# Residual rows stored in token order, expert rows added behind them, and the expert tile loop written out

## The chip, the core and the metric

One NeuronCore of a Trainium2 chip runs the whole program. TensorE (PE) multiplies, VectorE (DVE) and ScalarE (ACT) work element by element, GpSimd (POOL) issues the indirect DMAs, and SyncE (SP) issues the plain ones; 16 DMA engines carry the transfers of both. The metric is device time in microseconds; lower is better. The time before is 1905.05 us (median of three runs, 1902.78 to 1910.34).

## What is computed

The input is x, 32 sequences of 512 tokens with 256 channels (16,384 rows). The output is the sum of three things for each token:

```
xn  = layernorm(x)
out = x + mamba(xn) + moe(xn)

mamba(xn): xz = xn @ W_in^T; depthwise conv of 4 taps and silu; a state scan of 64 states
           over the 512 tokens of a sequence; gate with silu(z); @ W_out^T
moe(xn):   sel = argmax(softmax(xn @ gate_w + gate_b))          # one of 8 experts
           y   = xn @ expert_w[sel] + expert_b[sel]
```

x + mamba(xn) is called the residual row below, and y the expert row.

## The kernel before

**The pairs.** The 32 sequences are worked through as 16 pairs (NPAIR). Each engine has its own program for a step; a step does the second half of pair n (scan, gate, output product) while it does the first half of pair n + 1 (projection, convolution, routing). A pair has 1,024 tokens, as eight blocks (QB) of 128 rows. Steps for 12 pairs stand in loops of two, the others are written out. There is no scheduler: the order on each engine is the order in which the code is written, and semaphores tie the engines together.

**Routing.** For each pair, DVE works out a row number `pos` for each token: expert e owns a stretch of rows, and its tokens stand there one behind the other. POOL then scatters the normalised rows together with the token number (257 numbers a row) to a DRAM buffer `xs_dram` (eight indirect DMAs of 128 rows, line 1114). When the pair's output product is done, `add_residual` on DVE (line 837) has put the residual rows into the SBUF tile `res`, and POOL scatters them by the same `pos` into a second DRAM buffer, `rs_dram` (eight more, line 1114, called in `step` of the next pair). SP waits for that scatter (`rs_sent`) before it loads x of the next pair into `res` (`pair_loads`, line 310).

**The table.** After the last routing, DVE makes the table `tile_i`: for each of the NT = 136 tiles of 128 rows, the first row in the buffers, the column of the expert's weights, and the column of its bias. POOL fills the unfinished last tiles of the experts, whose token number is out of range, in both buffers (line 1155).

**The tile loop.** It stands at the end of the program on all five engines, as 17 turns of 8 tiles (TILE_RING), and it is what the change rewrites. At the head of each turn, PE, DVE and SP read eight entries of `tile_i` into registers (`of_tiles`, line 276: one read of the table's stretch and then two register instructions for each entry). For a tile:

- SP loads 128 rows of `xs_dram` (line 330) and 128 rows of `rs_dram` (line 333) into slot r of the ring of eight, when the slot's last output has landed (`out_sent`);
- PE turns the rows with two transposes into one of two PSUM banks (lines 582 and 583), one tile ahead; ACT copies them to SBUF (line 738); PE multiplies by the expert's weights (line 599, two matmuls of 128x256, which the trace shows as four) into one of four PSUM banks, when DVE has emptied it (`t_sum`);
- DVE copies the token numbers (line 1085), adds the bias to the residual rows (line 1088), and adds the product (line 1091);
- POOL scatters the sum to the tokens' rows of `out` with an indirect DMA (line 1169); rows without a token are left out by the bounds check.

```
row = of_tiles(mybir.EngineType.SP, i * TILE_RING + TILE_RING, NR - P)
for r in range(TILE_RING):
    sp_eng.wait_ge(out_sent[r], i * 16 + 16)
    load_xs(row[r], r)
    load_rs(row[r], r)
```

Of the kernel before, what the change touches and what calls it, by code (L numbers as in the profile page):

```python
# [7 lines left out]
P = 128  # L8
F32 = mybir.dt.float32
# [34 lines left out]
TILE_RING = 8  # L44

# [75 lines left out]
def mamba_moe(nc, x, w_in, w_x, w_out, conv, a_row, gate_w, gate_b, ew, eb, smap, mask, ident_d, upper_d,  # L121
# [10 lines left out]
    rs_dram = nc.dram_tensor("rs_dram", [NR, DM], F32, kind="Internal").ap()  # L132
    x_pair = x.rearrange("(n q p) d -> n p q d", p=P, q=QB)

    with ExitStack() as ctx:
# [11 lines left out]
        def banks(name):  # L147
# [83 lines left out]
        rs_sent = [sem(f"rs_sent{i}") for i in range(2)]  # L231
# [22 lines left out]
        rs_t = [free_late[:, r * DM:(r + 1) * DM] for r in range(TILE_RING)]  # L254
        xt_t = [free_late[:, (TILE_RING + r) * DM:(TILE_RING + r + 1) * DM] for r in range(2)]
        prod = yout_bank + level_bank
        tok_i = [pos[0][:, r:r + 1] for r in range(TILE_RING)]
# [11 lines left out]
        rs_got = [sem(f"rs_got{r}") for r in range(TILE_RING)]  # L269
        out_sent = [sem(f"out_sent{r}") for r in range(TILE_RING)]  # L270
        t_turned, t_copied, t_product, t_biased, t_tok, t_sum = map(
            sem, ("t_turned", "t_copied", "t_product", "t_biased", "t_tok", "t_sum"))

        def of_tiles(engine, first, most):

            return nc.values_load_multi_w_load_instructions(tile_i[0:1, bass.ds(first, TILE_RING)], engines=[engine],  # L276
                                                            min_val=0, max_val=most)[1]

# [7 lines left out]
        def _(sp_eng):  # L286
# [28 lines left out]
            after(sp_eng, rs_sent[0], 16 * QB * (NPAIR // 2))  # L315
# [3 lines left out]
            sp_eng.wait_ge(yout_done, YOUT * (NPAIR - 1))  # L319
# [6 lines left out]
            sp_eng.wait_ge(pads_sent, 32 * (E + 1))  # L326
# [5 lines left out]
            def load_rs(row, r):  # L332
                sp_eng.dma_start(rs_t[r], rs_dram[bass.ds(row, P), :]).then_inc(rs_got[r], 16)

# [4 lines left out]
            for par in range(2):  # L339
                sp_eng.wait_ge(rs_sent[par], 16 * QB * (NPAIR // 2))  # L340
            for r in range(TILE_RING):
                load_rs(row[r], r)
            with sp_eng.Fori(0, NT // TILE_RING - 1) as i:
                row = of_tiles(mybir.EngineType.SP, i * TILE_RING + TILE_RING, NR - P)
                for r in range(TILE_RING):

                    sp_eng.wait_ge(out_sent[r], i * 16 + 16)
                    load_xs(row[r], r)
                    load_rs(row[r], r)
# [3 lines left out]
        def _(pe):  # L353
# [226 lines left out]
            def turn_tile(r):  # L580
                ps = proj_bank[r % 2]
                pe.transpose(ps[:, 0:P], xs_t[r][:, 0:P], ident[:, :])  # L582
                pe.transpose(ps[:, P:2 * P], xs_t[r][:, P:2 * P], ident[:, :]).then_inc(t_turned, 1)  # L583

            with pe.Fori(0, NT // TILE_RING) as i:
                col = of_tiles(mybir.EngineType.PE, i * TILE_RING + NT, (E - 1) * KD * DM)
                pe.wait_ge(xs_got[0], i * 16 + 16)
                turn_tile(0)
                for r in range(TILE_RING):

                    if r < TILE_RING - 1:
                        pe.wait_ge(xs_got[r + 1], i * 16 + 16)
                        turn_tile(r + 1)
                    pe.wait_ge(t_copied, i * TILE_RING + (r + 1))

                    pe.wait_ge(t_sum, i * TILE_RING + (r + 1))
                    py = prod[r % 4]
                    for k in range(KD):
                        ins = pe.matmul(py[:, 0:DM], xt_t[r % 2][:, k * P:(k + 1) * P],  # L599
                                        ew_sb[:, bass.ds(col[r] + k * DM, DM)], start=(k == 0), stop=(k == KD - 1))  # L600
                    ins.then_inc(t_product, 1)
# [3 lines left out]
        def _(act):  # L605
# [129 lines left out]
            with act.Fori(0, NT // TILE_RING) as i:  # L735
                for r in range(TILE_RING):
                    act.wait_ge(t_turned, i * TILE_RING + (r + 1))
                    act.activation(xt_t[r % 2], proj_bank[r % 2][:, 0:DM], ACT.Copy).then_inc(t_copied, 1)  # L738
# [3 lines left out]
        def _(dve):  # L742
# [158 lines left out]
            def route_place(m, ch):  # L901
# [14 lines left out]
                after(dve, rs_sent[m.par], m.visits(16 * QB))  # L916
# [164 lines left out]
            with dve.Fori(0, NT // TILE_RING) as i:  # L1081
                col = of_tiles(mybir.EngineType.DVE, i * TILE_RING + 2 * NT, (E - 1) * DM)
                for r in range(TILE_RING):
                    dve.wait_ge(xs_got[r], i * 16 + 16)
                    dve.tensor_copy(tok_i[r], xs_t[r][:, DM:XS_W]).then_inc(t_tok, 1)  # L1085
                    dve.wait_ge(rs_got[r], i * 16 + 16)
                    dve.wait_ge(ew_loaded, 32)
# [7 lines left out]
        def _(pool):  # L1095
# [16 lines left out]
            def scatter(dst, rows_sb, pair, sent, blocks=range(QB)):  # L1112
                for q in blocks:
# [3 lines left out]
            def step(n, do_ab, do_cd, do_ln, before=True):  # L1117

                m, l = n.plus(1), n.plus(2)
                if before:  # L1120
                    after(pool, yout_done, n.plus(-1).count(YOUT, YOUT))
                    pass_waits(pool, pool_passed)
                for v in range(2 * CD):
                    if before:
                        scatter(rs_dram[:, :], res, n.plus(-1), rs_sent[1 - n.par], [v])
# [17 lines left out]
            step(Pair(0, -1), True, False, True, False)  # L1143
            step(Pair(0, 0), True, True, True, False)
            with pool.Fori(0, NPAIR // 2 - 2) as i:
                step(Pair(i, 1), True, True, True)
                step(Pair(i, 2), True, True, True)
            step(Pair(0, NPAIR - 3), True, True, True)
            step(Pair(0, NPAIR - 2), True, True, False)
            step(Pair(0, NPAIR - 1), False, True, False)  # L1150

            pool.wait_ge(pads_ready, 1)
            for dst, w in ((xs_dram, XS_W), (rs_dram, DM)):
                for e in range(E):
                    pool.indirect_dma_start(dst[:, :], bass.IndirectOffsetOnAxis(ap=pad_i[:, e:e + 1], axis=0),
                                            zero[:, 0:w], None).then_inc(pads_sent, 16)
                pool.dma_start(dst[DUMMY:NR, :], zero[:, 0:w]).then_inc(pads_sent, 16)

            for o in range(QB // 2):
                pool.wait_ge(yout_done, YOUT * (NPAIR - 1) + 2 * CD + o + 1)  # L1160
                scatter(rs_dram[:, :], res, Pair(0, NPAIR - 1), rs_sent[1], [2 * o, 2 * o + 1])
# [53 lines left out]
```

## Time and profile before

| what | value |
|---|---|
| median of three runs | 1905.05 us |
| the profiled execution's own time | 1907.42 us |
| its span in the trace | 1905.6 us |
| PE busy | 1756.2 us (92%) |
| DVE, ACT, POOL busy | 1224.4, 706.1, 482.3 us |
| moved by DMA | 130.22 MB |

The span is the time from the first to the last instruction in the trace; 1.8 us of the execution lie outside it. All times in the trace are counted from the span's start. A busy PE means that a matmul is under way, at whichever clock the chip grants; the granted clock is given beside it as a share of 2.4 GHz, so 0.50 is 1.2 GHz. "Issue" marks time in which an engine waited for nothing that the profile shows as another engine's or a DMA's work: its own sequencer was busy with register instructions, for instance.

### The profile page before, as it was taken

The numbers are of one execution on the slowest core, as the hardware profiler recorded it, in microseconds if no ns is written. First come the engines' busy times: TensorE is split into PE (matmuls) and PEld (weight loads), VectorE is DVE, ScalarE is ACT, GpSimd is POOL, SyncE is SP. The second block draws the span as 40 slices with busy tenths as digits, with TensorE's granted clock in tenths as the row PEclk, the third lists the DMA queues.
The fourth block names the chain that finished last, engine by engine and source line by source line (L and its number), as shares of the span: only waits on it lengthen the run. The fifth ranks groups of instructions, "written<-read, shape, count | busy, mean of one in ns | idle before, by whom it ended". The sixth has DMA issues, their size and how long they took to land. (4 is left out here: it accounts for less than half of the span.)

```text
span 1905.6 us, 31979 instructions
## 1 busy us (share of the span) xinstructions
PE 1756.2 (92%) x9744; PEld 1392.2 (73%) x9745; DVE 1224.4 (64%) x2930; ACT 706.1 (37%) x1419; POOL 482.3 (25%) x483
## 2 busy tenths in 40 slices
PE   5799999999999999999999999999999997977877
PEld 4677777777877787778777877777777876766655
DVE  4767676666767676767666767666676757454544
ACT  3434444433444343434434344434344432122221
POOL 1111303030303030302121120303030304355565
PEclk9899999999999999999999999999999997988888
DMA  4010202020202011110102020202020102477775
GB/s 129 6 39 1 89 1 89 1 91 1 89 1 91 1 51 39 43 49 28 62 19 73 4 86 2 90 1 89 1 89 1 68 0 87 144 229 229 222 226 172
DMA packets 97503, 130.22 MB, mean 68 GB/s; under 512 B 12796, under 2 KB 83967, under 8 KB 97216
## 3 DMA queue, kind: packets, MB, share of 16 engines
q1 hardware_dynamic: 77664, 75.43, 13.2%
q0 software_dynamic: 19680, 52.79, 7.7%
q8 instruction: 85, 1.39, 0.3%
q14 instruction: 74, 0.61, 0.1%
HBM read 75.41 MB, written 53.81 MB: 68 GB/s over the span
## 5 line engine op out<-in xcount | busy, mean ns | idle before, releaser
L777 DVE SCALAR_TENSOR_TENSOR xc<-proj,convs,xc 128x511 f32<-128x511 f32 (+2 forms) x384 | 287.1, 748 | 178.9 <-ACT xc L626 165.8
L494 PE MATMUL yout<-gm,xct 128*128 128x512 f32 (+3 forms) x1024 | 298.5, 440 | 0.7 <-issue 0.7
L471 PEld LDWEIGHTS level<-fac 64*128 64x128 f32 x1792 | 221.1, 192 | 84.7 <-issue 82.2
L494 PEld LDWEIGHTS yout<-gm,xct 128*128 128x128 f32 x1024 | 184.8, 191 | 109.7 <-issue 63.4
L471 PE MATMUL level<-fac 64*128 64x64 f32 x1792 | 250.9, 282 | 10.4 <-DVE gm L809 10.4
L398 PE MATMUL proj<-xt_hi,win_hi 128*128 128x512 f32 x512 | 227.2, 444 | 8.4 <-DVE xc L777 7.6
L1114 POOL DMA_INDIRECT xs_dram<-xn,pos x128 | 126.6, 989 | 335.4 <-DVE pos L917 301.3
L398 PE MATMUL proj<-xt_lo,win_hi 128*128 128x512 f32 x512 | 204.5, 399 | 0.0
L398 PE MATMUL proj<-xt_hi,win_lo 128*128 128x512 f32 x512 | 203.9, 398 | 0.0
L626 ACT ACTIVATE xc<-proj,convs 128x512 f32<-128x512 f32 x128 | 99.5, 777 | 238.4 <-PE proj L398 238.4
L821 DVE SCALAR_TENSOR_TENSOR xc<-xc,convs,yout 128x512 f32<-128x512 f32 x128 | 95.5, 746 | 125.1 <-PE yout L494 125.0
L1099 POOL TENSOR_SCALAR var_eps<-mv 128x8 f32<-128x8 f32 x16 | 3.9, 241 | 636.3 <-DVE mv L751 636.3
L809 DVE COPY_PREDICATED gm<-masks,level 128x256 f32<-128x256 uint8 x224 | 115.8, 517 | 74.8 <-PE level L471 69.7
L1169 POOL DMA_INDIRECT out_x<-xc,pos x136 | 135.6, 997 | 101.7 <-DVE pos L1085 64.1
L623 ACT ACTIVATE gz<-proj 128x512 f32<-128x512 f32 x128 | 76.4, 597 | 217.5 <-PE proj L398 217.4
L510 PE MATMUL yout<-wout_hi,gy_hi 128*128 128x256 f32 x512 | 147.5, 288 | 1.3 <-DVE res L837 1.0
L510 PE MATMUL yout<-wout_hi,gy_lo 128*128 128x256 f32 x512 | 145.7, 285 | 0.0
L510 PE MATMUL yout<-wout_lo,gy_hi 128*128 128x256 f32 x512 | 145.4, 284 | 0.0
L1114 POOL DMA_INDIRECT rs_dram<-res,pos x128 | 123.0, 961 | 61.2 <-issue 37.8
L398 PEld LDWEIGHTS proj<-xt_hi,win_hi 128*128 128x128 f32 x512 | 97.2, 190 | 39.1 <-DVE xc L777 10.6
L738 ACT ACTIVATE xc<-proj 128x256 f32<-128x256 f32 x136 | 50.7, 383 | 193.1 <-PE proj L583 192.3
L412 PE MATMUL stage<-wx,xc 128*128 128x129 f32 x1024 | 117.1, 274 | 0.4 <-ACT lgt L608 0.4
(167 smaller groups left out, 3178.5 us busy)
## 6 DMA issues: line engine op xcount, KB each, us to landing
xn<-xs_dram SPq DMA_DIRECT2D x136, 128.5 KB, 3.0
xc<-rs_dram SPq DMA_DIRECT2D x136, 128.0 KB, 3.2
xn<-in_x SPq DMA_DIRECT2D x16, 1024.0 KB, 7.9
res<-in_x SPq DMA_DIRECT2D x16, 1024.0 KB, 5.7
out_x<-xc,pos POOLq DMA_INDIRECT x136, 3.7
xs_dram<-xn,pos POOLq DMA_INDIRECT x128, 2.6
rs_dram<-res,pos POOLq DMA_INDIRECT x128, 2.4
xc<-in_ew SPq DMA_DIRECT2D x1, 2048.0 KB, 19.0
```

The costliest lines, as they stand in the source:

```text
L398: ins = pe.matmul(ps[:, :], wi[:, k, w], xi[:, k, ab, :], start=(n == 0), stop=(n == 3 * KD - 1))
L412: ins = pe.matmul(ps[:, s * w:(s + 1) * w], blk(xc[m.par], ab, j)[:, c, :], wx[:, c, :], start=(c == 0), stop=(c == CD - 1))
L471: ins = pe.matmul(ps[:, j * P // 2:(j + 1) * P // 2], kq, right, start=True, stop=True)
L494: ins = pe.matmul(ps[:, j * P:L], xct[:, j, c * P:(c + 1) * P], gm[:, ab, j * L:(j + 1) * L - j * P], start=(j == 0), stop=(j == KB - 1))
L510: ins = pe.matmul(ps[:, s * DM:(s + 1) * DM], g[:, c, :], w[:, c, :], start=(k == 0), stop=(k == 3 * CD - 1))
L623: act.activation(gz[m.par][:, c, ab, :], proj_bank[u % 2][:, :], ACT.Silu).then_inc(z_done, 1)
L626: act.activation(xc[m.par][:, c, ab, :], proj_bank[u % 2][:, :], ACT.Identity, scale=convs[:, c, DC - 1:DC], bias=convs[:, c, DC:DC + 1]). ...
L777: ins = dve.scalar_tensor_tensor(out_c[:, s:L], proj_bank[u % 2][:, 0:L - s], convs[:, c, DC - 1 - s:DC - s], out_c[:, s:L], ALU.mult, ALU ...
L809: dve.copy_predicated(right, masks[:, l * w:(l + 1) * w].rearrange("p (g h) -> p g h", h=h).unsqueeze(1) .to_broadcast([P, KB, g, h]), lev ...
L821: dve.scalar_tensor_tensor(y, y, convs[:, c, DC + 1:DC + 2], yout_bank[u % 2][:, :], ALU.mult, ALU.add).then_inc(yout_done, 1)
L1114: pool.indirect_dma_start(dst, bass.IndirectOffsetOnAxis(ap=pos[pair.par][:, q:q + 1], axis=0), rows_sb[:, q, :], None).then_inc(sent, 16)
L1169: pool.indirect_dma_start(out[:, :], bass.IndirectOffsetOnAxis(ap=tok_i[r], axis=0), rs_t[r], None, bounds_check=T - 1, oob_is_err=False). ...
```

## The change

**Residual rows.** `rs_dram` is gone, with its scatters, its padding and its loads. `out` itself takes the residual rows: SP stores `res` of a pair in one plain DMA of 1 MB in token order when `add_residual` is done (`yout_done`), waits until it has landed (`res_sent`), and then loads x of the next pair. The last pair's rows go in four stores of two blocks each.

**Expert rows.** DVE adds the bias to the product in one instruction and puts the sum into a ring `y_t`; the residual does not pass through the tile loop any more. POOL's indirect DMA of a tile now adds to the rows of `out` (`compute_op=ALU.add`). POOL starts the first of them when all residual stores have landed.

**The tile loop.** On PE and DVE it is written out for 136 tiles; SP, ACT and POOL keep their loops of eight. PE and DVE read one table entry at a time (`of_tile`), for eight tiles before the first tile and then one behind each tile, for the tile eight further on. PE turns tiles three ahead (TURN_AHEAD) into four banks, and there are four copies `xt_t`. SP loads a slot anew when PE has turned its tile and DVE has taken its token numbers (`t_turned`, `t_tok`), no longer when the output has landed; that wait (`out_sent`) is now on DVE, ahead of the copy of the token numbers.

```
 def pair_loads(n):
-    after(sp_eng, rs_sent[n.par], n.visits(16 * QB, 16 * QB))
+    after(sp_eng, yout_done, n.count(YOUT, YOUT))
+    sp_eng.dma_start(out_pair[n.i * 2 + n.off], res[:, :, :]).then_inc(res_sent, 16)
+    after(sp_eng, res_sent, n.count(16, 16))
     sp_eng.dma_start(res[:, :, :], x_pair[n.i * 2 + n.off + 1]).then_inc(res_loaded, 16)
...
 with sp_eng.Fori(0, NT // TILE_RING - 1) as i:
     row = of_tiles(mybir.EngineType.SP, i * TILE_RING + TILE_RING, NR - P)
     for r in range(TILE_RING):
-        sp_eng.wait_ge(out_sent[r], i * 16 + 16)
+        sp_eng.wait_ge(t_turned, i * TILE_RING + (r + 1))
+        sp_eng.wait_ge(t_tok, i * TILE_RING + (r + 1))
         load_xs(row[r], r)
-        load_rs(row[r], r)
...
-with pe.Fori(0, NT // TILE_RING) as i:
-    col = of_tiles(mybir.EngineType.PE, i * TILE_RING + NT, (E - 1) * KD * DM)
...
+col = [tile_column(t) for t in range(TILE_RING)]
+pe.wait_ge(stage_copied, STAGE * NPAIR)
+for t in range(TURN_AHEAD):
+    turn_tile(t)
+for t in range(NT):
+    if t + TURN_AHEAD < NT:
+        turn_tile(t + TURN_AHEAD)
+    pe.wait_ge(t_copied, t + 1)
+    pe.wait_ge(t_sum, t + 1)
+    for k in range(KD):
+        ins = pe.matmul(prod[t % 4][:, 0:DM], xt_t[t % 4][:, k * P:(k + 1) * P],
+                        ew_sb[:, bass.ds(col[t % TILE_RING] + k * DM, DM)], start=(k == 0), stop=(k == KD - 1))
+    ins.then_inc(t_product, 1)
+    if t + TILE_RING < NT:
+        col[t % TILE_RING] = tile_column(t + TILE_RING)
...
-            dve.tensor_tensor(rs_t[r], rs_t[r], eb_sb[:, bass.ds(col[r], DM)], ALU.add).then_inc(t_biased, 1)
-            dve.wait_ge(t_biased, i * TILE_RING + (r + 1))
-            dve.wait_ge(t_product, i * TILE_RING + (r + 1))
-            dve.tensor_tensor(rs_t[r], prod[r % 4][:, 0:DM], rs_t[r], ALU.add).then_inc(t_sum, 1)
+    if turn:
+        dve.wait_ge(out_sent[r], turn * 16)
+    dve.tensor_copy(tok_i[r], xs_t[r][:, DM:XS_W]).then_inc(t_tok, 1)
+    dve.wait_ge(t_product, t + 1)
+    dve.tensor_tensor(y_t[r], prod[t % 4][:, 0:DM], eb_sb[:, bass.ds(col[r], DM)], ALU.add).then_inc(t_sum, 1)
+    if t + TILE_RING < NT:
+        col[r] = tile_bias(t + TILE_RING)
...
+pool.wait_ge(res_sent, 16 * (NPAIR - 1 + QB // 2))
 with pool.Fori(0, NT // TILE_RING) as i:
...
-            pool.indirect_dma_start(out[:, :], bass.IndirectOffsetOnAxis(ap=tok_i[r], axis=0), rs_t[r], None,
-                                    bounds_check=T - 1, oob_is_err=False).then_inc(out_sent[r], 16)
+            pool.indirect_dma_start(out[:, :], bass.IndirectOffsetOnAxis(ap=tok_i[r], axis=0), y_t[r], None,
+                                    bounds_check=T - 1, oob_is_err=False, compute_op=ALU.add).then_inc(out_sent[r], 16)
```

On PE, the loop before begins a turn with the read of eight entries and then goes on with the tiles. TENSOR_LOAD is the read of the table, and ISA stands for register instructions; `proj`, `yout` and `level` are PSUM banks, and `xc` is the buffer that holds the weights and the turned rows:

```order
L276 TENSOR_LOAD tile_i
L276 ISA x16
L587 ISA
L582 MATMUL proj<-ident,xn 128x128 [waits xs_got0]
L583 MATMUL proj<-ident,xn 128x128
L582 MATMUL proj<-ident,xn 128x128 [waits xs_got1]
L583 MATMUL proj<-ident,xn 128x128
L594 REGISTER_ALU
L599 ISA [waits t_sum,t_copied]
L599 MATMUL yout<-xc 128x256
L599 ISA
L599 MATMUL yout<-xc 128x256
```

After the change, one tile on PE is this (the first tile; 136 such pieces stand one behind the other):

```order
L590 MATMUL stage<-ident,xn 128x128 [waits xs_got3]
L591 MATMUL stage<-ident,xn 128x128
L608 ISA [waits t_sum,t_copied]
L608 MATMUL yout<-xc 128x256
L608 ISA
L608 MATMUL yout<-xc 128x256
L281 TENSOR_LOAD tile_i
L281 ISA x2
```

The read moved from the head of eight tiles to behind each tile's two products, with two register instructions for its one entry, and the transposes of the tile three further on stand ahead of the products.

On DVE, one tile of the loop before (`pos` is the token numbers, `gz` the bias):

```order
L1085 CAST pos<-xn 128x1 [waits xs_got1]
L1088 ISA [waits ew_loaded,rs_got1]
L1088 TENSOR_TENSOR xc<-xc,gz 128x256
L1089 REGISTER_ALU
L1091 TENSOR_TENSOR xc<-yout,xc 128x256 [waits t_product,t_biased]
```

And one tile after it:

```order
L1101 CAST pos<-xn 128x1 [waits out_sent5,xs_got5]
L1103 ISA [waits t_product]
L1103 TENSOR_TENSOR xc<-yout,gz 128x256
L281 TENSOR_LOAD tile_i
L281 ISA x2
```

One of the two additions is gone, the wait for the landed output of eight tiles ago came to the copy of the token numbers, and each tile now ends with a read of the table.

## Rows read from the trace of the kernel before

**Rows 1.** The page: busy time by engine, then 40 slices of the span.

```profile
PE 1756.2 (92%) x9744; PEld 1392.2 (73%) x9745; DVE 1224.4 (64%) x2930; ACT 706.1 (37%) x1419; POOL 482.3 (25%) x483
PE   5799999999999999999999999999999997977877
PEclk9899999999999999999999999999999997988888
DMA  4010202020202011110102020202020102477775
```

**Rows 2.** Stretches: length; PE, PEld, DVE, ACT, POOL busy; clock; DMA share; GB/s.

```profile
50.00:1640.00 1590.00, 1523.55 (x8704) 1209.36 (x8705) 1073.22 (x2447) 632.61 (x1251) 332.29 (x328) 0.98 0.13 44
1700.00:1860.00 160.00, 124.64 (x545) 98.59 (x544) 76.52 (x271) 33.43 (x91) 92.19 (x93) 0.86 0.73 226
```

**Rows 3.** Chain of waits through one turn: start, us, what.

```profile
1757.81 2.51 issue
1760.32 0.32 PE proj L582
...
1761.31 1.26 PE yout L599 x4
1762.57 0.21 PE proj L582
1762.79 0.21 PE proj L583
1763.00 1.71 PE yout L599 x4
...
1768.45 0.11 PE proj L582
1768.56 0.11 PE proj L583
1768.67 0.87 PE yout L599 x4
...
1771.48 2.56 issue
```

**Rows 4.** Three stretches of that turn, with columns as in rows 2.

```profile
1757.90:1761.80 3.90, 1.14 (x6) 0.89 (x7) 0.58 (x2) 0.66 (x2) 2.95 (x3) 1.00 0.87 264
1762.20:1765.60 3.40, 3.40 (x12) 2.65 (x11) 1.68 (x7) 0.77 (x2) 0.98 (x1) 0.50 0.76 234
1765.60:1771.50 5.90, 5.88 (x31) 4.71 (x30) 4.14 (x16) 1.53 (x4) 4.00 (x4) 1.00 0.58 185
```

**Rows 5.** Line 276, table reads: count, ns min/median/max, first and last start.

```profile
L276 SPq FUSED_REGOPS  x136: 147/147/170, 1636.4 to 1881.2; - x136
L276 PEldq FUSED_REGOPS  x136: 146/146/165, 1660.1 to 1885.1; - x136
L276 DVEq FUSED_REGOPS  x136: 183/183/210, 1662.0 to 1886.0; - x136
L276 PEldq TENSOR_LOAD <-tile_i x17: 591/652/1049, 1659.1 to 1882.2; - x17
L276 DVEq TENSOR_LOAD <-tile_i x17: 595/747/1010, 1661.1 to 1883.3; - x17
```

**Rows 6.** Chain of waits on SP's queue: one read of eight entries.

```profile
1697.20 0.58 SPq L276
1697.81 0.15 SPq L276
1698.09 0.15 SPq L276
...
1699.60 0.15 SPq L276
```

**Rows 7.** Timeline: start, us, engine, line, operation, idle before in brackets.

```profile
1690.21 0.33 SPq L330 DMA_DIRECT2D xn<-xs_dram  x1
1690.73 0.33 SPq L333 DMA_DIRECT2D xc<-rs_dram  x1
1740.45 0.14 DVE L1085 CAST pos<-xn 128x1 int32<-128x1 f32 x1
1740.51 0.42 DVE L1088 TENSOR_TENSOR xc<-xc,gz 128x256 f32<-128x256 f32 x1
1744.25 0.98 POOL L1169 DMA_INDIRECT out_x<-xc,pos  x1 [0.30 <-issue]
1745.54 0.98 POOL L1169 DMA_INDIRECT out_x<-xc,pos  x1 [0.30 <-issue]
```

**Rows 8.** POOL's transfers out: count, ns min/median/max, first and last start.

```profile
L1155 POOL DMA_INDIRECT xs_dram<-gz,pad_i x8: 956/959/962, 1610.4 to 1619.3; - x8
L1157 POOL DMA_DIRECT2D xs_dram<-gz x1: 604/604/604, 1620.2 to 1620.2; - x1
```

**Rows 9.** DMA issues: count, KB each, median us from issue to landing.

```profile
xn<-xs_dram SPq DMA_DIRECT2D x136, 128.5 KB, 3.0
xc<-rs_dram SPq DMA_DIRECT2D x136, 128.0 KB, 3.2
out_x<-xc,pos POOLq DMA_INDIRECT x136, 3.7
```

**Rows 10.** Timeline where the tile loop begins.

```profile
1660.93 0.69 DVE L837 TENSOR_TENSOR res<-yout,res 128x512 f32<-128x512 f32 x1 [2.03 <-PE yout L510]
1669.86 1.23 POOL L1169 DMA_INDIRECT out_x<-xc,pos  x1 [5.74 <-DVE xc L1091]
```

**Rows 11.** End of the chain of waits.

```profile
1900.48 0.98 POOL out_x L1169
```

More of the change, by code:

```diff
@@ L230, in mamba_moe @@
         xs_sent = [sem(f"xs_sent{i}") for i in range(2)]
-        rs_sent = [sem(f"rs_sent{i}") for i in range(2)]
+        res_sent = sem("res_sent")
         res_loaded = sem("res_loaded")
@@ L277, in of_tiles, with of_tile @@
                                                             min_val=0, max_val=most)[1]
+        def of_tile(engine, at, most):
+            return nc.values_load_multi_w_load_instructions(tile_i[0:1, at:at + 1], engines=[engine],
+                                                            min_val=0, max_val=most)[1][0]
         block = ctx.enter_context(nc.Block())
@@ L337, in _ @@
                 load_xs(row[r], r)
-            for par in range(2):
-                sp_eng.wait_ge(rs_sent[par], 16 * QB * (NPAIR // 2))
-            for r in range(TILE_RING):
-                load_rs(row[r], r)
+            for o in range(QB // 2):
+                sp_eng.wait_ge(yout_done, YOUT * (NPAIR - 1) + 2 * CD + o + 1)
+                sp_eng.dma_start(out_pair[NPAIR - 1][:, 2 * o:2 * o + 2, :],
+                                 res[:, 2 * o:2 * o + 2, :]).then_inc(res_sent, 16)
             with sp_eng.Fori(0, NT // TILE_RING - 1) as i:
@@ L578, in _, with turn_tile @@
             pe.wait_ge(table_ready, 1)
[L580 to L583, printed above, removed]
-            with pe.Fori(0, NT // TILE_RING) as i:
-                col = of_tiles(mybir.EngineType.PE, i * TILE_RING + NT, (E - 1) * KD * DM)
[L587 to L601, printed above, removed]
+            def turn_tile(t):
+                pe.wait_ge(xs_got[t % TILE_RING], t // TILE_RING * 16 + 16)
+                ps, x_t = turned[t % 4], xs_t[t % TILE_RING]
+                pe.transpose(ps[:, 0:P], x_t[:, 0:P], ident[:, :])
+                pe.transpose(ps[:, P:2 * P], x_t[:, P:2 * P], ident[:, :]).then_inc(t_turned, 1)
@@ L1080, in _, with tile_bias @@
             dve.wait_ge(table_ready, 1)
[L1081 to L1087, printed above, removed]
-                    dve.tensor_tensor(rs_t[r], rs_t[r], eb_sb[:, bass.ds(col[r], DM)], ALU.add).then_inc(t_biased, 1)
-                    dve.wait_ge(t_biased, i * TILE_RING + (r + 1))
-                    dve.wait_ge(t_product, i * TILE_RING + (r + 1))
-                    dve.tensor_tensor(rs_t[r], prod[r % 4][:, 0:DM], rs_t[r], ALU.add).then_inc(t_sum, 1)
+            def tile_bias(t):
+                return of_tile(mybir.EngineType.DVE, 2 * NT + t, (E - 1) * DM)
+            col = [tile_bias(t) for t in range(TILE_RING)]
+            dve.wait_ge(ew_loaded, 32)
+            for t in range(NT):
+                r, turn = t % TILE_RING, t // TILE_RING
+                dve.wait_ge(xs_got[r], turn * 16 + 16)
+                if turn:
[5 more added lines that the diff above has]
+                    col[r] = tile_bias(t + TILE_RING)
         @block.gpsimd
@@ L1110, in state_products, with scatter, step @@
                 pool.tensor_tensor(dta[:, :, :], bdt[:, :, :], bc[:, 1, :, :], ALU.mult).then_inc(bdtc_ready, 1)
-            def scatter(dst, rows_sb, pair, sent, blocks=range(QB)):
-                for q in blocks:
+            def scatter(dst, rows_sb, pair, sent):
+                for q in range(QB):
                     pool.indirect_dma_start(dst, bass.IndirectOffsetOnAxis(ap=pos[pair.par][:, q:q + 1], axis=0),
                                             rows_sb[:, q, :], None).then_inc(sent, 16)
-            def step(n, do_ab, do_cd, do_ln, before=True):
+            def step(n, do_ab, do_ln):
                 m, l = n.plus(1), n.plus(2)
[L1120 to L1125, printed above, removed]
                 if do_ln:
@@ L1142, in _ @@
             pool.tensor_copy(masks[:, :], mask_stage).then_inc(large_ready, 1)
-            step(Pair(0, -1), True, False, True, False)
-            step(Pair(0, 0), True, True, True, False)
+            step(Pair(0, -1), True, True)
+            step(Pair(0, 0), True, True)
             with pool.Fori(0, NPAIR // 2 - 2) as i:
[L1146 to L1150, printed above, removed]
-            pool.wait_ge(pads_ready, 1)
[L1153 to L1161, printed above, removed]
+                step(Pair(i, 1), True, True)
+                step(Pair(i, 2), True, True)
+            step(Pair(0, NPAIR - 3), True, True)
+            step(Pair(0, NPAIR - 2), True, False)
+            pool.wait_ge(pads_ready, 1)
+            for e in range(E):
+                pool.indirect_dma_start(xs_dram[:, :], bass.IndirectOffsetOnAxis(ap=pad_i[:, e:e + 1], axis=0),
+                                        zero[:, :], None).then_inc(pads_sent, 16)
+            pool.dma_start(xs_dram[DUMMY:NR, :], zero[:, :]).then_inc(pads_sent, 16)
+            pool.wait_ge(res_sent, 16 * (NPAIR - 1 + QB // 2))
             with pool.Fori(0, NT // TILE_RING) as i:
```

27 lines of the change are left out of this document (13 added, 14 removed).

## The prediction

> **What bounds the kernel now.** I began with the page. PE is busy for 1756.2 of 1905.6 us, and the 40 slices show two parts: up to about 1640 us PE is full at a clock near 1.0 with the DMA engines idle most of the time, and in the last sixth PE, clock and DMA all stand at 7 or 8 tenths [rows 1]. The table of stretches says the same in numbers: 1523.55 us of 1590 us busy for the pairs, and 124.64 of 160 us, clock 0.86, DMA share 0.73, in the tile loop [rows 2]. The reader is to see that the pairs are bound by PE, and that in the tile loop nothing is full.
>
> So I followed the chain of waits through one turn of the loop. From one "issue" to the next it is 1771.48 - 1757.81 = 13.67 us for eight tiles, 1.71 us a tile [rows 3]. It runs through PE alone, and it has three pieces. First, 2.51 us in which PE has nothing, because its sequencer is reading the eight table entries. Then 1761.31 - 1760.32 = 0.99 us until the first product, for the first transposes and ACT's copy. Then the tiles: late in the turn, one takes 0.11 + 0.11 + 0.87 = 1.09 us, early in the turn 0.21 + 0.21 + 1.71 = 2.13 us. The granted clock explains these: it is 1.00 while PE idles, 0.50 (1.2 GHz) for the 3.4 us that follow, though PE is busy throughout them, and 1.00 again behind that [rows 4]. So the turn is 2.51 (reads) + 0.99 (start) + 7 x 1.09 + 0.87 = 8.5 (work), and the rest, 1.7 us, is what the slow tiles cost.
>
> **The pairs: nothing.** The change takes eight indirect DMAs a pair off POOL, 8 x 1.29 us (two scatters start 1745.54 - 1744.25 = 1.29 us apart [rows 7]), and puts one 1 MB store and a wait on SP's queue. POOL is busy for 332.29 us of 1590 there, and the DMA share is 0.13 [rows 2], so neither is what PE waits for. What stands behind SP's new wait is the load of x into `res`, which the old wait for the scatter held up too and for longer, and the next load of x into `xn`; both are wanted most of a step later. I cost this at nothing, and the cover is PE's own work. Padding of `rs_dram` goes as well (eight indirect DMAs and a plain one); the loads that waited for it started some 20 us ahead of their use, so that is nothing either.
>
> **The start of the loop.** PE and DVE now make eight single reads before the first tile. A single read is the load of the table plus one entry. On SP, entries follow each other at (1699.60 - 1697.81) / 7 = 0.26 us, and the first of them 0.61 us behind the load's start [rows 6]. PE's load takes 0.652 us in the median and DVE's 0.747; PE's register instruction is as long as SP's, DVE's 0.036 us longer [rows 5]. With 0.03 us behind the load, as on SP, a read is 0.68 + 0.26 = 0.94 us on PE and 0.78 + 0.29 = 1.07 us on DVE. DVE begins at 1661.1 as before, behind the last residual; 8 x 1.07 = 8.6 gives 1669.7 us, and with the first sum the first output goes at about 1670.3. Before, it went at 1669.86 [rows 10]. PE begins at 1659.1, has its eight at 1666.6, and the first product 1.7 us later, ahead of DVE. The residual stores land in between. So the start costs half a microsecond.
>
> **One tile in the written-out loop.** From here on, four engines and the DMA engines each have a time for a tile; the slowest sets the pace, since rings of four banks and eight slots lie between them.
>
> *PE's array*: 1.09 us at full clock [rows 3]. The stall of 2.5 us, behind which the clock fell, is cut into single reads, so I take the full clock.
>
> *PE's sequencer*: a read, 0.94 us; a wait and two register instructions; four matmuls to hand over. For a register instruction I take half of what lies between two issues of SP beyond the issue itself, (0.52 - 0.33) / 2 = 0.09 us, and for a hand-over at most the 0.06 us between two starts on DVE [rows 7]. That is 0.94 + 3 x 0.09 + (0 to 4 x 0.06) = 1.21 to 1.45 us; I take 1.38. It runs beside the array and not behind it, because the sequencer is ahead of the array: PE stood idle for 2.51 us at the head of a turn, while a load and eight entries alone are 0.68 + 8 x 0.26 = 2.76 us, before the branch.
>
> *DVE's sequencer*: 1.07 + 2 x 0.09 + 2 x 0.06 = 1.37 us. Its array work, a copy of 0.14 and one addition of 0.42 where there were two, fits inside.
>
> *POOL*: a plain scatter is 1.29 us. No row shows an adding one. It reads the same indices and names the same rows, so it isn't cheaper. From below the bound is 1.29 us; from above, another whole pass over 128 rows without indices, as in the plain transfer of 0.604 us [rows 8], makes 1.89. I take 1.45, near the plain scatter, which it resembles most, and half of a half pass above it.
>
> *DMA*: a turn of 13.67 us at a share of 0.73 [rows 2, 3] is 1.25 us a tile for three transfers of 128 KB [rows 9], 0.42 each. The load of `rs_dram` goes, 0.42; the add must also read the old rows. From below that is nothing more, 0.84 us a tile; as one more transfer it is 1.25 again; if an added row costs three plain ones, 1.67. I take 1.25.
>
> *SP*: 0.52 + 0.09 us a load and 3.2 us of reading for eight is 1.0 us a tile. A slot is free five tiles before PE needs its new rows, over 7 us; 3.2 us of reading, an issue and the landing in 3.0 us [rows 9] just fit.
>
> The pace is thus POOL's 1.45 us, with PE and DVE close behind, in place of 1.71.
>
> **The sum.** First output at 1670.3; 135 more at 1.45 us are 195.8, so the last starts at 1866.1. From the last output's start to the end of the span it was 1905.6 - 1900.48 = 5.1 us [rows 11]; an add that lands 1 us later makes it 6.1. The span is 1872 us. The profiled execution's own time was 1.8 us over its span and 2.4 us over the median of the runs, so against the median the forecast is 1872 us, 33 us or 1.7% faster.
>
> **A rule against the reads.** Rows 5 have 0.59 us as the least that a load of the table took on PE. The Trainium skill, DMA: Bandwidth & Descriptors, section Latency and other measured facts, puts a floor of about 600 ns under such a load and says that the compiler gathers four to spread it; the trace agrees on the floor. By that rule the change goes the wrong way, 136 loads on each engine where there were 17. The sum above holds because of the cover, not the count; the third rival is the case in which the cover fails.
>
> **Rivals.**
>
> *The plain pace (faster).* The add costs POOL nothing and the hand-overs on PE are free. Then POOL's 1.29 us is the pace: 1670.3 + 135 x 1.29 + 5.1 = 1849.6 us. For it speaks that 956 to 962 ns is the same for any indirect transfer in the trace [rows 8]; against it, that PE and DVE come out above 1.29.
>
> *POOL writes more for each row.* An added row has a third address, its old value. Half of the plain transfer's 0.604 us more makes 1.59 us, and the whole makes 1.89: 1891 and 1931 us. The point from which there is no gain is a pace of (1905.6 - 1670.3 - 6.1) / 135 = 1.70 us, an add of 0.4 us. The Trainium skill, same page, section SDMA does more than copy, describes the adding unit as one that reduces two streams, and the section SWDGE vs HWDGE vs iDMA gives a plain transfer one read and one write descriptor a row; by these a third descriptor would give 1.59, and no run here shows it yet.
>
> *The reads are not hidden (slower).* If PE's sequencer starts a load only when the array has run dry, a tile is 1.09 + 0.94 = 2.03 us: 1670.3 + 274 + 6 = 1950 us. It decides from 1.70 - 1.09 = 0.61 us of a read uncovered. The 2.51 against 2.76 us speaks against it, but it is one place.
>
> *The DMA engines are the bound (slower).* Their share was 0.73 before. If an add takes three plain transfers' time it is 1.67 us, 1902 us; with four, 2.09 us and 1959 us. It decides from an add that costs three. For it speaks that the add is the only transfer of the kernel whose write has to wait for a read of DRAM; against it, that the engines work on many rows at once.
>
> *The change does not do what it says*: that would be stores in order that hold up the pairs. SP's queue has most of a step to spare, so I give it next to nothing.
>
> **How the numbers follow.** The forecast (a pace of 1.33 to 1.60 us, 1856 to 1892 us, the half-pass case of 1.59 in it) gets 0.55; the plain pace 0.09; more than half a pass on POOL, 1892 to 1931 us, 0.16; the reads not hidden 0.08; the DMA bound 0.12. A measurement can tell about 0.5% here, 9.5 us. Faster than 1895.5 are the first two and a little of the third, 0.66; within 0.5% some of the third and the mildest of the DMA bound, 0.09; slower the rest, 0.25. For a range with 8 in 10 I go from 1848, just under the plain pace, to 1925, which leaves out the dearest of the slower cases.
>
> **What would show it.** In the trace after: the stretch up to 1640 us unchanged; granted clock at or near 1.00 in the whole loop and no idle of 2.5 us on PE; POOL's indirect DMAs 1.45 us apart, with their length telling the add's price (1.0 us if plain, 1.3 with a third address); a read of 0.9 to 1.1 us on PE and DVE for each tile; DMA share below 0.9. The prediction is wrong if the adds start further than 1.7 us apart: because they are long on POOL itself, because POOL waits for DVE and DVE for `out_sent` (then the DMA engines bind), or because PE idles by about a read in each tile.

## The result, and the profile after

| kernel | median us | lowest to highest | ratio to before, 95% interval |
|---|---|---|---|
| before | 1904.44 | 1902.78 to 1910.34 | |
| after | 1929.88 | 1929.11 to 1931.54 | 1.0125 [1.0104, 1.0145] |

Each median is of four executions. The change makes the kernel 25 us slower. The forecast was 1872 us, 33 us faster; the time lies 5 us above the upper end of the range.

The page of the changed kernel, busy time first, then some of its slices, and the two stretches of [rows 2] with the same columns (length; PE, PEld, DVE, ACT, POOL busy; clock; DMA share; GB/s):

```profile
PE 1754.5 (91%) x9744; PEld 1377.8 (71%) x9744; DVE 1187.2 (62%) x2793; ACT 707.4 (37%) x1419; POOL 426.8 (22%) x346
POOL 1201101010101010102020202010110103288887
PEclk9899999999999999999999999999999997999998
DMA  3010202020202020202020201101020205388885
...
50.00:1640.00 1590.00, 1524.38 (x8696) 1210.84 (x8697) 1073.72 (x2447) 632.00 (x1249) 208.72 (x199) 0.97 0.14 44
1700.00:1860.00 160.00, 115.94 (x512) 80.85 (x511) 48.27 (x172) 32.56 (x85) 133.77 (x87) 0.95 0.85 140
```

Against [rows 1, 2] the pairs have not moved: PE is busy 1524.38 us of 1590 where it was 1523.55, and POOL is 124 us lighter, which nothing felt. Everything happens in the tile loop. There fewer tiles fit into the same 160 us: PE did 512 matmuls in them where it did 545, at about the same busy time for one, while its clock rose from 0.86 to 0.95. DVE's work fell, and POOL's rose from 92.19 to 133.77 us of 160. POOL's transfers of the whole loop (count; ns min/median/max; first and last start), and two of them in the timeline (start, us, idle before in brackets):

```profile
L1172 POOL DMA_INDIRECT out_x<-xc,pos x136: 1554/1555/1653, 1671.5 to 1922.8; - x136
...
1755.38 1.55 POOL L1172 DMA_INDIRECT out_x<-xc,pos  x1 [0.30 <-issue]
1757.24 1.55 POOL L1172 DMA_INDIRECT out_x<-xc,pos  x1 [0.30 <-issue]
```

This answers [rows 7, 11]. The instruction that took 0.98 us takes 1.555 us; the 0.30 us between two of them is what it was. From the first to the last start, (1922.8 - 1671.5) / 135 = 1.861 us a tile, and 1.555 + 0.305 = 1.860. In the stretch from 1700 us, 133.77 us of work and 87 gaps of 0.30 us fill the 160 us. So POOL has no idle time except its own gap, and it is the bound. The whole span follows: 1671.5 + 135 x 1.861 + 5.8 behind the last start = 1928.5 us, against 1928.6 in the trace.

Two views name another culprit. The chain of waits by line, as shares of the span, and the waits of the loop (engine, tile and line, what it waited for: us, times, longest):

```profile
DMA out_x<-xc,pos 8%; PE yout L501 1%; PE level L478 1%; DVE xc L1103 1%; POOL out_x L1172 1%; PE yout L517 1%; PE yout L608 1%; PE level L608 0%; DVE pos L1101 0%; DMA xn<-xs_dram 0%; PE proj L590 0%; SPq L276 0%; PE proj L591 0%; PE stage L489 0%; PE stage L491 0%
...
DVE pos L1101 <- DMA out_x<-xc,pos: 156.0, 122, 2.4
POOL out_x L1172 <- DVE pos L1101: 62.4, 11, 59.3
POOL out_x L1172 <- issue: 28.7, 94, 0.3
POOL out_x L1172 <- DVE xc L1103: 9.5, 31, 0.3
```

The chain gives 8% to the DMAs of the output and 1% to POOL, and DVE stands for 156.0 us at its new wait, `out_sent`, for outputs that have not landed. Read alone, this says that the DMA engines bind. But apart from the 59.3 us before its first output, POOL's own waits are all 0.3 us long: whoever is named as their releaser had come before the gap was over. DVE waits because the ring of eight fills up ahead of a slow POOL: by 1755.3 us DVE had begun 51 copies of token numbers and POOL only 45 of its DMAs. Runs 3 and 6 below test this reading.

### The profile page after: what moved, and what is told of

Same layout as the page of the kernel before. It is cut to its first block and busy times, and to the rows that moved or that the text cites. A ratio compares the mean times of both kernels' runs of the same rounds, so it can differ in the third digit from the quotient of the medians.

```text
span 1928.6 us, 31242 instructions
## 1 busy us (share of the span) xinstructions
PE 1754.5 (91%) x9744; PEld 1377.8 (71%) x9744; DVE 1187.2 (62%) x2793; ACT 707.4 (37%) x1419; POOL 426.8 (22%) x346
## 5 line engine op out<-in xcount | busy, mean ns | idle before, releaser
L1172 POOL DMA_INDIRECT out_x<-xc,pos x136 | 211.7, 1556 | 100.5 <-DVE pos L1101 62.4
L1101 DVE CAST pos<-xn 128x1 int32<-128x1 f32 x136 | 20.9, 154 | 164.7 <-DMA out_x<-xc,pos 156.0
L419 PEld LDWEIGHTS stage<-wx,xc 128*128 128x128 f32 x1024 | 115.6, 191 | 0.8 <-issue 0.8
```

The source lines that it names most:

```text
L419: ins = pe.matmul(ps[:, s * w:(s + 1) * w], blk(xc[m.par], ab, j)[:, c, :], wx[:, c, :], start=(c == 0), stop=(c == CD - 1))
```

## The experiments

The theory at the outset: POOL's longer instruction is the whole loss, and the rest of the change does what the prediction says. The rivals: the DMA engines bind, since an add moves more; or the single reads on PE and DVE cost time. The pace is read from POOL's first and last start in each run:

| run | what | us | pace, us a tile |
|---|---|---|---|
| before | | 1904.44 | 1.708 |
| after | | 1929.88 | 1.861 |
| 1 | after, plain scatter | 1852.61 | 1.293 |
| 2 | after, loops of eight on PE and DVE | 1930.49 | 1.861 |
| 3 | after, half the columns added | 1932.31 | 1.861 |
| 4 | after, half the rows added | 1909.83 | 1.721 |
| 5 | after, plain scatter of half the rows | 1844.24 | 1.250 |
| 6 | after, one more load a tile | 1931.83 | 1.861 |
| 7 | before, with the written-out loop alone | 1887.20 | 1.538 |
| 8 | as 7, residual loads issued by ACT | 1869.91 | 1.433 |

Runs 3 to 6 are single executions; the others are medians of 4 to 6. Before had 1905.26 to 1905.40 us beside them.

### 1. The add taken away

```
-    bounds_check=T - 1, oob_is_err=False, compute_op=ALU.add).then_inc(out_sent[r], 16)
+    bounds_check=T - 1, oob_is_err=False).then_inc(out_sent[r], 16)
```

> The changed kernel with the adding taken away from the last DMA: expert rows overwrite the residual rows, so the output lacks the residual. Theory POOL (the adding DMA's 1.555 us on POOL plus the 0.305 us gap, 1.86 us a tile, is the pace): POOL's DMA goes back to 0.985 us, the next pace is POOL's 1.29 to PE/DVE's 1.45, so 135 x (0.41 to 0.57) = 55 to 77 us less than 1930: 1853 to 1875. Rival DMA (the adds' landing and DVE's wait for it set the pace): the add's second read goes too, so faster also, but then the waits of DVE for landed outputs shrink by as much; this run alone does not part the two. Rival loop (the written-out loop itself costs): stays above 1905.

Measured: 1852.61 us, ratio 0.9726 [0.9705, 0.9747]. POOL's transfers, the stretch (columns as above), and the DMA queue of POOL in the same stretch (packets, MB, share of 16 engines), of this kernel:

```profile
L1172 POOL DMA_INDIRECT out_x<-xc,pos x136: 983/985/1032, 1669.6 to 1844.1; - x136
...
1700.00:1820.00 120.00, 112.36 (x571) 86.96 (x570) 54.45 (x190) 36.31 (x95) 91.67 (x94) 0.99 0.66 204
q0 software_dynamic: 4458, 11.74, 25.8%
```

One keyword is worth 77 us. Without it the pace is 1.293 us, which is 0.985 + 0.305: POOL still binds, so in this kernel PE, DVE, SP and the DMA engines all need 1.29 us a tile or less. This is the prediction's plain pace, 1.29 us, and within 3 us of its time, 1849.6. The run alone doesn't tell POOL's own length from the load on the DMA engines, whose share fell too, from 0.85 to 0.66; runs 3 and 6 do.

### 2. The loop not written out

PE and DVE go back to loops of eight with one read of eight entries a turn, and PE turns one tile ahead again; the four banks, the add and the early loads stay.

```
-for t in range(NT):
-    if t + TURN_AHEAD < NT:
-        turn_tile(t + TURN_AHEAD)
+with pe.Fori(0, NT // TILE_RING) as i:
+    col = of_tiles(mybir.EngineType.PE, i * TILE_RING + NT, (E - 1) * KD * DM)
...
-for t in range(NT):
-    r, turn = t % TILE_RING, t // TILE_RING
...
+def turn_sums(i, first):
+    col = of_tiles(mybir.EngineType.DVE, (0 if first else i * TILE_RING + TILE_RING) + 2 * NT, (E - 1) * DM)
...
+turn_sums(0, True)
+with dve.Fori(0, NT // TILE_RING - 1) as i:
+    turn_sums(i, False)
```

> The changed kernel with PE and DVE back in loops of eight with one read of eight entries a turn; the adding DMA and the residual stores stay. Theory POOL: PE's and DVE's pace of up to 1.71 us stays below 1.86, so no change against the changed kernel: 1925 to 1935. Rival loop (single reads on PE and DVE hold the loop up): clearly faster than 1930, below 1915. If the written-out loop hid something that now comes back: above 1940.

Measured: 1930.49 us, ratio 1.0121 [1.0095, 1.0146]; the same as after, as theory POOL had it. POOL's transfers and the stretch, with columns as above:

```profile
L1166 POOL DMA_INDIRECT out_x<-xc,pos x136: 1554/1555/1653, 1673.1 to 1924.4; - x136
1700.00:1820.00 120.00, 94.29 (x416) 74.10 (x414) 36.81 (x135) 25.82 (x69) 100.36 (x65) 0.87 0.89 141
```

The clock falls to 0.87 again, as in [rows 2], but the pace does not move. Beside the add, the written-out loop buys nothing: what it saves lies under POOL.

### 3. Half the bytes

`out` is seen as rows of 128 numbers; the token numbers are doubled, and 128 of the 256 columns are added.

```
+out_half = out[0:T, :].rearrange("t (h d) -> (t h) d", h=2)
...
-pool.indirect_dma_start(out[:, :], bass.IndirectOffsetOnAxis(ap=tok_i[r], axis=0), y_t[r], None,
+pool.indirect_dma_start(out_half, bass.IndirectOffsetOnAxis(ap=tok_i[r], axis=0), y_t[r][:, 0:P], None,
...
```

> The changed kernel with only 128 of the 256 columns of each expert row added (the rest is left out; the indices are doubled in DVE's copy): as many rows and indices on POOL, half the bytes on the DMA engines. Theory POOL: the DMA stays at 1.55 us on POOL and the time within 0.5% of 1930, while the DMA share falls from 0.85 by a quarter. Rival DMA: the pace follows the bytes, the time falls below 1905 and POOL waits for DVE.

Measured: 1932.31 us (one run). The stretch and POOL's transfers:

```profile
L1173 POOL DMA_INDIRECT out_x<-xc,pos x136: 1554/1555/1654, 1673.5 to 1924.7; - x136
1700.00:1820.00 120.00, 90.22 (x392) 66.32 (x391) 36.12 (x129) 25.01 (x66) 100.48 (x65) 0.90 0.65 105
```

This is theory POOL. The DMA share falls from 0.85 to 0.65 and the time does not follow. The DMA engines are not the bound, and POOL's 1.555 us does not depend on the bytes.

### 4 and 5. Half the rows, with and without the add

The indirect DMA takes 64 of the tile's 128 rows, adding in run 4 and plain in run 5.

```
-pool.indirect_dma_start(out[:, :], bass.IndirectOffsetOnAxis(ap=tok_i[r], axis=0), y_t[r], None,
+pool.indirect_dma_start(out[:, :], bass.IndirectOffsetOnAxis(ap=tok_i[r][0:64, :], axis=0), y_t[r][0:64, :], None,
...
```

> The changed kernel with only 64 of the 128 rows of each tile added (the others are left out): half the rows on POOL and half the bytes. Theory POOL with a price per row: POOL's DMA falls from 1.555 to about 0.8 to 1.0 us, the pace to PE's and DVE's 1.0 to 1.4 us, the time to 1815 to 1870. If POOL's price of an add were fixed: 1.555 us stays and the time stays near 1930.

> The changed kernel with a plain scatter of 64 of the 128 rows of each tile (no adding, the other rows left out), as the plain partner of the run with 64 added rows (1.416 us on POOL, against 1.555 us for 128). If the price of adding is a fixed one per DMA, the plain DMA also loses some 0.14 us by half its rows, or less, 0.985 to about 0.85 to 0.95 us, and adding costs about 0.55 us at either size. If it is a price per row: the two differ by half of 0.57 us, so plain at 64 rows would be 1.13 us, longer than at 128, which cannot be. Time 1845 to 1853.

Measured: 1909.83 and 1844.24 us (one run each). POOL's transfers, adding first, then plain:

```profile
L1172 POOL DMA_INDIRECT out_x<-xc,pos x136: 1412/1416/1522, 1670.8 to 1903.1; - x136
```

```profile
L1172 POOL DMA_INDIRECT out_x<-xc,pos x136: 903/907/959, 1669.8 to 1838.5; - x136
```

Run 4 came out between its two cases, near the fixed price: POOL's 1.416 us and the gap are still the whole pace of 1.721. Run 5's length lies in the expected 0.85 to 0.95 us. There POOL's 0.907 + 0.305 = 1.21 is no longer the whole pace of 1.250, so the rest of the loop needs about that. The four lengths tell what kind of price the add is. At 64 rows it costs 1.416 - 0.907 = 0.51 us, at 128 rows 1.555 - 0.985 = 0.57. So 64 rows are worth 0.06 us of it; if that goes on in a straight line, which these two sizes can't show, 128 rows are worth 0.12, and some 0.45 us come once with every DMA. The prediction's second rival had the right instruction for the wrong reason: a third address for each row would have halved with the rows, and only the 0.12 us can be that. With the rows halved the adding loop is still slower than a plain loop of 128 rows (1852.61 us). What POOL does in the 0.45 us no view shows; that stays open.

### 6. One more load beside the add

SP issues a second load of 128 KB for each tile into buffers that nobody reads.

```
+sp_eng.wait_ge(more_got[r % 4], i * 32 + (16 + 16 * (r // 4)))
+sp_eng.dma_start(more_t[r % 4], xs_dram[bass.ds(row[r], P), 0:DM]).then_inc(more_got[r % 4], 16)
```

> The changed kernel with one more load of 128 KB a tile, whose rows nobody reads (as many bytes as the load of residual rows that the change took away). The DMA engines carry 1.63 us of work in a tile of 1.86 us by the share of 0.85 to 0.89; with 0.42 us more it is 2.05. Theory POOL with the DMA engines close behind: the pace goes to about 2.05 us, 1671 + 277 + 6 = 1954 us, and POOL begins to wait. If the engines have room beyond what their share says: 1930, unchanged.

Measured: 1931.83 us (one run). POOL's transfers, the stretch, the two DMA queues in it (packets, MB, share), and the output's DMAs (count, median us from issue to landing):

```profile
L1180 POOL DMA_INDIRECT out_x<-xc,pos x136: 1554/1555/1654, 1672.9 to 1924.2; - x136
1700.00:1820.00 120.00, 88.03 (x395) 64.19 (x396) 36.20 (x130) 25.35 (x66) 100.21 (x65) 0.93 1.00 213
q1 hardware_dynamic: 19004, 17.34, 50.9%
q0 software_dynamic: 9201, 8.11, 49.2%
out_x<-xc,pos POOLq DMA_INDIRECT x65, 5.2
```

The DMA share stands at 1.00, an add lands 0.7 us later than the 4.5 us of the kernel after, and the pace is still 1.861: the 2.05 us and 1954 us of the first theory failed, and its other case came. POOL's instruction kept its length, 1.555 us, so it is not a wait for busy DMA engines that makes it long. That is the clearest answer to the chain of waits, which had put the landing of the outputs at the head.

### 7. The loop alone, without the add

Can the part that works be kept? The kernel before, with its residual buffer and plain scatter, gets the written-out loop: single reads and three tiles ahead on PE and DVE, rows loaded again as soon as PE and DVE have used them, residual rows four tiles later when the output has landed. SP's part of the edit:

```
-with sp_eng.Fori(0, NT // TILE_RING - 1) as i:
-    row = of_tiles(mybir.EngineType.SP, i * TILE_RING + TILE_RING, NR - P)
-    for r in range(TILE_RING):
-        sp_eng.wait_ge(out_sent[r], i * 16 + 16)
-        load_xs(row[r], r)
-        load_rs(row[r], r)
+rows_of = {}
+for t in range(TILE_RING, NT + RS_LAG):
+    r, turn = t % TILE_RING, t // TILE_RING
+    if t < NT:
+        if r == 0:
+            rows_of[turn] = of_tiles(mybir.EngineType.SP, t, NR - P)
+        sp_eng.wait_ge(t_turned, t - TILE_RING + 1)
+        sp_eng.wait_ge(t_tok, t - TILE_RING + 1)
+        load_xs(rows_of[turn][r], r)
+    u = t - RS_LAG
+    if u >= TILE_RING:
+        sp_eng.wait_ge(out_sent[u % TILE_RING], u // TILE_RING * 16)
+        load_rs(rows_of[u // TILE_RING][u % TILE_RING], u % TILE_RING)
```

> The kernel before (residual rows scattered and loaded, plain scatter out) with the written-out loop alone: PE and DVE written out with single reads, three tiles turned ahead, and SP written out so that a slot's xs rows are loaded when turned and its residual rows four tiles later, when its output has landed. Theory POOL: nothing adds, so the next pace is POOL's 1.29 us, or SP's two issues of 0.52 us and a read of eight, 1.36 to 1.43 us, or the DMA engines' 1.25: 1670 + 135 x (1.29 to 1.45) + 5 gives 1850 to 1871, faster than both kernels by 2% or more. Rival (a ring of eight waits for landed outputs as before): 1.6 to 1.71 us a tile, 1890 to 1905.

Measured: 1887.20 us, ratio 0.9891 [0.9868, 0.9915]. It beats both kernels, but the expectation of 1850 to 1871 us failed; the rival's 1890 to 1905 failed too. POOL's transfers, the chain of waits from 1740 to 1775 us by line, SP's queue around one read of the table, and what SP waited for from 1700 to 1820 us:

```profile
L1194 POOL DMA_INDIRECT out_x<-xc,pos x136: 982/985/1233, 1675.9 to 1883.5; - x136
by line: SPq L341 25.6%; SPq L338 24.1%; issue 21.3%; SPq L279 16.6%; DMA xc<-rs_dram 11.9%; SPq L358 0.9%; DVE pos L1109 0.3%; DVEq L1111 0.1%
1744.63 0.33 SPq L341 DMA_DIRECT2D xc<-rs_dram  x1
1745.20 0.77 SPq L338 DMA_DIRECT2D xn<-xs_dram  x1
1746.15 0.33 SPq L341 DMA_DIRECT2D xc<-rs_dram  x1
1749.63 0.33 SPq L338 DMA_DIRECT2D xn<-xs_dram  x1
SPq L358 <- DVE pos L1109: 2.9, 6, 1.1
```

Here the chain runs mostly along a queue that hardly rests, since SP stood at waits for 2.9 of 120 us: two issues of 0.52 to 0.57 us a tile (from 1749.63 on, one follows the other), and for every eight tiles a step of 3.5 us (1746.15 to 1749.63) in place of one of 0.55, in which SP reads the table. That is 2 x 0.54 + 2.9 / 8 = 1.44 us, some issues take longer (the 0.77 here, and one of 2.02 us at 1766.26), and the pace is 1.538. So with the residual rows in the loop, SP looks like the next bound; run 8 tests it. In this execution, the slowest of the six, the first output also went 6 us later than in [rows 10].

### 8. The residual loads off SP

ACT issues the loads of residual rows and reads their table entries; for that its loop is written out, and SP's loop of eight comes back with the loads of normalised rows alone. ACT's part of the edit:

```
+for t in range(NT):
+    act.wait_ge(t_turned, t + 1)
+    act.activation(xt_t[t % 4], turned[t % 4][:, 0:DM], ACT.Copy).then_inc(t_copied, 1)
+    u = t + 1
+    if TILE_RING <= u < NT:
+        r, turn = u % TILE_RING, u // TILE_RING
+        act.wait_ge(out_sent[r], turn * 16)
+        act.dma_start(rs_t[r], rs_dram[bass.ds(rs_row[r], P), :]).then_inc(rs_got[r], 16)
+    if u % TILE_RING == TILE_RING - 1 and u + 1 < NT:
+        rs_row = of_tiles(mybir.EngineType.Activation, u + 1, NR - P)
```

> This is the run with the loop alone (plain scatter, residual rows still carried through their own buffer), with one thing moved: the loads of residual rows in the tile loop are issued by ScalarE, one after each copy, and SyncE keeps the loads of the normalised rows in its loop of eight. Theory A (SyncE's queue with two issues and the reads set the pace of 1.538 us in the run with the loop alone): SyncE now has 0.52 us a tile and 3 us of reading for eight, 0.9 us; ScalarE has a copy of 0.38, an issue of 0.55 and 3 us of reading for eight, 1.3 us; so the next bound is GpSimd's plain scatter at 1.29 us or ScalarE beside it: pace 1.29 to 1.40 us, first output at 1670 to 1676 us, last at 1844 to 1865, time 1852 to 1874 us. Rival B (three transfers a tile, or the way from a landed output through the load of residual rows to the next sum, set the pace, and SyncE was only the place where it showed): pace stays at 1.50 us or more, time 1880 us or more.

Measured: 1869.91 us (1869.37 to 1873.44), ratio 0.9817 [0.9796, 0.9838]. POOL's transfers, the stretch, and ACT's waits in it:

```profile
L1192 POOL DMA_INDIRECT out_x<-xc,pos x136: 982/985/1235, 1669.5 to 1862.9; - x136
1700.00:1820.00 120.00, 103.61 (x517) 79.14 (x516) 71.42 (x252) 33.05 (x86) 84.23 (x84) 0.99 0.89 277
ACT xc L747 <- issue: 29.2, 34, 4.2
ACT xc L747 <- DMA out_x<-xc,pos: 27.0, 22, 2.5
```

The time came out as theory A had it, and the pace fell below rival B's 1.50, so SP's queue was the bound of the run before. Between the two traces 14 us come from the pace, 135 x 0.105, and 6.4 from the earlier first output. The pace, 1.433 us, is a little over the 1.29 to 1.40 expected: of the 120 us, ACT now stands 29.2 without a releaser, up to 4.2 at a time, as at its own reads of the table (2.83 us at the one of 1753 us), and 27.0 at `out_sent`, and 0.14 us a tile above POOL's 1.29 remain. Which of the two waits makes them was not tested. This is the fastest kernel of the study that writes the whole sum, 35 us below before. The DMA engines moved 277 GB/s here at a share of 0.89, all of it plain, and 140 GB/s at 0.85 in the kernel after.

## Why the prediction was wrong

**The term that failed is POOL's.** The prediction took 1.45 us for the adding scatter, between 1.29 and 1.89, because it resembles the plain scatter most. It measured 1.861, at the upper end. 135 x (1.861 - 1.45) = 55.5 us, and the span is 1928.6 - 1872 = 56.6 us over the forecast: start (1.2 us late) and end (0.3 us early) are nearly all the rest. The formula and the identity of the pace-setter were right. The rival "POOL writes more for each row" had 1931 us at its upper end, and the pace of 1.70 us from which there is no gain was right too; but the case got 0.16, and the range was cut below its end. That its upper end, 1.89 us, came so near was luck: it priced another pass over 128 rows, and runs 4 and 5 show a cost that hardly goes with the rows. A cost that no row shows, with bounds 1.29 and 1.89 around a break-even of 1.70, does not carry a chance of 0.66 for faster.

**Where the gain went.** It came and was more than given back on the same engine. Run 1 against before: some 52 us gained by the loop and by the residual rows being out of it, in a kernel whose output lacks them. After against run 1: 77 us lost, 135 x 0.57.

**The pairs: nothing.** Right; PE's 1524.38 against 1523.55 us.

**The start.** 1670.3 predicted, 1671.5 measured, but by another path. The prediction had DVE's reads last. The chain of waits on PE (start, us, what), and the stretch of its first matmuls:

```profile
1662.36 4.06 issue
1666.42 0.45 PE proj L590
...
1668.36 1.71 PE yout L608 x4
1670.07 0.21 PE proj L590
...
1672.13 0.86 PE level L608 x4
...
1666.50:1670.40 3.90, 3.90 (x15) 3.43 (x16) 0.35 (x2) 1.53 (x4) 0.00 (x0) 0.50 0.12 34
```

PE idles for 4.06 us while its sequencer ends the eight reads, then turns four tiles, and does this and the first product at half the clock (0.50), as in [rows 4]. The first product was ready at 1670.07, not 1668.3, while DVE made its first copy at 1667.98 and then waited for it. That the time is right to 1.2 us is in part luck. Behind that the matmuls of a product take 0.86 us again.

**The clock.** Taken as full; the stretch shows 0.95 after, and 0.99 in run 1, where PE has less to wait for. Nearly right, and behind POOL it did not matter: run 2 keeps the pace at 0.87. The sign of no idle of 2.5 us on PE did not come true, neither at the start nor in the loop, where PE stood up to 2.6 us for rows still on their way.

**PE's and DVE's sequencers: too dear.** 1.38 and 1.37 us were taken; run 1 shows that both need 1.29 or less, and run 5 1.25. The term at fault is the read. Line 281, which answers [rows 5]:

```profile
L281 PEldq TENSOR_LOAD <-tile_i x136: 295/301/631, 1660.3 to 1891.7; - x136
L281 DVEq TENSOR_LOAD <-tile_i x136: 297/304/616, 1662.4 to 1897.3; - x136
...
L281 PEldq TENSOR_LOAD <-tile_i x2: 301/301/301, 1665.0 to 1665.7; - x2
```

A load of one entry takes 0.30 us in the median, not the 0.65 and 0.75 us of a load of eight, though some take twice that. PE's eight ahead of the loop, of which the last row has the last two, start (1665.7 - 1660.3) / 7 = 0.77 us apart, not 0.94. With 0.30 in place, the terms are an estimated 1.38 - 0.35 = 1.03 and 1.37 - 0.44 = 0.93 us. The Trainium skill, DMA: Bandwidth & Descriptors, section Latency and other measured facts, puts a floor of about 600 ns under such a load; the loads of eight come near it (591 ns at least on PE, 523 on SP), the loads of one do not, and the measurement decides. The rival built on the reads did not come about.

**The DMA engines.** 1.25 us was taken for load and add. The queues of the kernel after, from 1700 to 1820 us (packets, MB, share), and the DMAs of that stretch:

```profile
q0 software_dynamic: 9309, 8.23, 55.2%
q1 hardware_dynamic: 9353, 8.55, 29.7%
...
xn<-xs_dram SPq DMA_DIRECT2D x65, 128.5 KB, 2.9
out_x<-xc,pos POOLq DMA_INDIRECT x65, 4.5
```

An add takes 0.552 x 120 / 65 = 1.02 us of the 16 engines, a plain scatter of run 1 took 0.258 x 120 / 94 = 0.33: by busy time an add costs three plain ones, which is what the last rival supposed. With the load, 0.55 us, it is 1.57 us a tile, above the 1.25 taken and below POOL's 1.861. So that rival had about the right price and the wrong place: it lies under POOL, and even a share of 1.00 (run 6) left the pace as it was. The price is not fixed either: in run 6 the add took 0.492 x 120 / 65 = 0.91 us and a load 0.509 x 120 / 132 = 0.46, 1.83 us a tile in place of the expected 2.05.

**SP.** 1.0 us was taken; run 1 bounds it at 1.29. PE waits now and then for the rows that SP loads, but POOL's pace covers that. Only with the second load back (run 7) does SP bind.

## What to carry to other kernels

When a change brings in a form of instruction that no row of the profile shows, and its bounds lie on both sides of the break-even, measure that form first; a resemblance to a known one is no price. In a loop of several engines, look for the engine whose only idle time is its own gap between two instructions: here it was the bound, whatever the chain of waits and the busy share of the DMA engines said, for ahead of it the ring had filled up, and the waits landed on others. A change of several parts is worth splitting: here the loop was good for 35 us (run 8) once the add was left out and a second engine shared the issuing of loads.

## What the runs showed of the hardware

- An indirect DMA that adds occupies GpSimd for 1.555 us at 128 rows and 1.416 at 64; a plain one for 0.985 and 0.907. Of the add's extra, an estimated 0.45 us is per DMA, from these two sizes, and the length does not depend on the width of a row (1.555 us at 128 and at 256 columns).
- An add of 128 rows leaves 9309 / 65 = 143 packets in the DMA records, a plain scatter 4458 / 94 = 47, and it keeps the 16 engines busy three times as long. At 64 rows it is 5600 / 70 = 80 and 3141 / 99 = 32 (runs 4 and 5): one packet more for each added row, and one for about four plain rows, with some 16 besides in either form. The bytes on record are the same, 127 and 125 KB a tile, so the GB/s of the add count each row once. The Trainium skill, DMA: Bandwidth & Descriptors, section SWDGE vs HWDGE vs iDMA, gives each DMA operation one read and one write descriptor. A third one for each added row, from which the prediction had 1.59 us, falls short of the 1.861 measured, and GpSimd's extra time hardly goes with the rows.
- The busy share of the DMA engines is a poor measure of the room that is left: 0.85 at 140 GB/s with adds, 0.89 at 277 GB/s with plain transfers alone, and 1.00 at 213 GB/s with adds and an unchanged pace.
- A load of one table entry takes 0.30 us in the median on PE and DVE, one of eight 0.65 and 0.75 [rows 5].
